# Tile 0's keys and gates of a delta-rule recurrence fetched, and the keys squared, at the end of the stage before

## The edit

At the end of `layers`, the sync queue loads the first tile's keys of groups 0 to 6 (of 8) right after the last pair's transpose and ahead of the stores of the pair before it; the gates' logits are loaded before the final waits on stores. POOL squares and sums these seven groups' keys after its last work in `layers`, ACT takes the root and DVE adds 1e-6 and inverts. After the barrier only group 7's keys are loaded and squared. The gates are opened in another order (the factor of v first). v's groups 0 to 3 are scaled by DVE, 4 to 7 by POOL. Step 0 has no product with k, no reduction, no decay and no difference (the state is zero); the state matmul of step 0 starts the accumulation, and the clearing memset and matmuls are gone. q and k have tensors of their own; keys and gates of slot 0 lie in memory kept from the earlier stage.

```diff
+                def load_keys(i, slot):
+                    if isinstance(i, int) and i == NP - 1:
+                        sp.wait_ge(mix_copied, done(NP - 1))
+                        for g in range(G - 1):
+                            src = d["qkv"][1, 0, g * (B // G):(g + 1) * (B // G)].rearrange("b (h e) t -> (b h) (e t)", h=NH)
+                            sp.dma_start(ahead.k[:, g].rearrange("p e t -> p (e t)"), src).then_inc(ahead.k_loaded[g], 16)
-                turns(sp, [(turn_xn, 2), (turn_x2, 0), (store_qkv, 3), (store_gates, 2), (store_hidden, 1)], NP)
+                turns(sp, [(turn_xn, 2), (load_keys, 2), (turn_x2, 0), (store_qkv, 3), (store_gates, 2), (store_hidden, 1)], NP)
+                sp.wait_ge(ab_stored, stored_to(2 * NP))
+                for kind, to in ((0, ahead.alpha), (1, ahead.beta)):
+                    sp.dma_start(to, d["ab"][kind].rearrange("(g b) h t -> (b h) g t", g=G)).then_inc(ahead.ab_loaded, 16)
...
+                pool.wait_ge(mix_turned, done(NP - 1))
+                for g in range(G - 1):
+                    pool.wait_ge(ahead.k_loaded[g], 16)
+                    k = ahead.k[:, g].rearrange("p e t -> p (e t)")
+                    steps(nc.gpsimd.tensor_tensor(squares, k, k, ALU.mult))
+                    for rows_left in (DH // 2, DH // 4, DH // 8):
+                        n = rows_left * TB
+                        steps(nc.gpsimd.tensor_tensor(squares[:, 0:n], squares[:, 0:n], squares[:, n:2 * n], ALU.add))
+                    nc.gpsimd.tensor_tensor(ahead.sums[:, g], squares[:, 0:TB], squares[:, TB:2 * TB], ALU.add).then_inc(k_summed, 1)
...
+                dve.wait_ge(k_rooted, 1)
+                nc.vector.tensor_scalar(ahead.sums[:, 0:G - 1], ahead.sums[:, 0:G - 1], 1e-6, None, ALU.add).then_inc(k_added, 1)
+                dve.wait_ge(k_added, 1)
+                nc.vector.reciprocal(ahead.inv[:, 0:G - 1], ahead.sums[:, 0:G - 1])
...
+                act.wait_ge(k_summed, G - 1)
+                nc.scalar.activation(ahead.sums[:, 0:G - 1], ahead.sums[:, 0:G - 1], ACT.Sqrt).then_inc(k_rooted, 1)
...
-                for g in range(G):
-                    pool.wait_ge(k_loaded[g], 16)
-                    nc.gpsimd.tensor_tensor(o[:, 1, g], qk[:, 0, 1, g], qk[:, 0, 1, g], ALU.mult).then_inc(k_squared, 1)
+                pool.wait_ge(k_loaded, 16)
+                nc.gpsimd.tensor_tensor(o[:, 1, G - 1], keys[0][:, G - 1], keys[0][:, G - 1], ALU.mult).then_inc(k_squared, 1)
...
-                for g in range(G):
+                pool.sem_inc(v_scaled, GC)
+                for g in range(GC, G):
                     pool.wait_ge(v_loaded[g], 16)
                     scale_v(0, g, 0)
+                pool.wait_ge(v_opened, 1)
...
-                nc.scalar.activation(k_scale[:], k_scale[:], ACT.Exp, scale=-1.0).then_inc(ab_opened, 1)
-                nc.scalar.activation(alpha[:], alpha[:], ACT.Sigmoid).then_inc(ab_opened, 1)
-                nc.scalar.activation(v_scale[:], v_scale[:], ACT.Sigmoid).then_inc(ab_opened, 1)
+                nc.scalar.activation(v_scale, v_scale, ACT.Exp, scale=-1.0).then_inc(ab_opened, 1)
+                nc.scalar.activation(k_scale, k_scale, ACT.Sigmoid).then_inc(ab_opened, 1)
+                nc.scalar.activation(alpha, alpha, ACT.Sigmoid).then_inc(ab_opened, 1)
...
+                            if isinstance(tb, int) and tb == 0 and opening and st == 0:
+                                if x == 1:
+                                    scale_first_k(1)
+                                dve.sem_inc(prod[x], 1)
+                                dve.sem_inc(red[x], 1)
+                                continue
...
+                nc.vector.tensor_tensor(v[:, 0, 0:GC], v[:, 0, 0:GC],
+                                        v_scale[:, 0:GC, 0:TB].rearrange("p g (a t) -> p g a t", a=1).broadcast_to([P, GC, DH, TB]),
+                                        ALU.mult).then_inc(v_opened, 1)
```

More of the change, by code:

```diff
@@ L115, in __init__ @@
         self.wp_whole = whole[:, 2 * H2 * H:2 * H2 * H + NW]
+class Ahead:
+    def __init__(self, s, sems, mixed_sb, dims):
+        T, TB, DH, G = dims["T"], dims["TB"], dims["D"] // dims["NH"], dims["B"] * dims["NH"] // P
+        whole = mixed_sb[:].rearrange("p h b r m -> p (h b r m)")
+        n, m = G * DH * TB, G * T
+        self.k = whole[:, 0:n].rearrange("p (g e t) -> p g e t", g=G, e=DH)
+        self.alpha = whole[:, n:n + m].rearrange("p (g t) -> p g t", g=G)
+        self.beta = whole[:, n + m:n + 2 * m].rearrange("p (g t) -> p g t", g=G)
+        norms = s.sb("norms", [P, 2, G, TB])
+        self.sums, self.inv = norms[:, 0], norms[:, 1]
+        self.spare = norms[:].rearrange("p k g t -> p k (g t)")
+        self.sems = sems
+        self.k_loaded, self.ab_loaded = sems.sems("k_loaded", G - 1), sems.sem("ab_loaded")
 ROW_SCALE, WEIGHT_MAX = 1024.0, 16384.0
@@ L540, in _, with layers @@
                                 ALU.subtract).then_inc(shrunk, 1)
-def layers(nc, d, dims, mixed_sb, halves):
+def layers(nc, d, dims, mixed_sb, halves, ahead):
     B, T, D, M, H = dims["B"], dims["T"], dims["D"], dims["M"], dims["H"]
@@ L760, in _ @@
                              (shift_x3_again, 1), (add_output_bias, 2)], NP)
+                steps = Steps(pool, k_step)
+                squares = mix[:].rearrange("p s h m -> p (s h m)")
+                pool.wait_ge(mix_turned, done(NP - 1))
[7 more added lines that the diff above has]
+                    nc.gpsimd.tensor_tensor(ahead.sums[:, g], squares[:, 0:TB], squares[:, TB:2 * TB], ALU.add).then_inc(k_summed, 1)
+                    pool.wait_ge(k_summed, g + 1)
             @block.vector
@@ L1073, in _, with delta_scan @@
                            (project_first, 3), (summed, 2), (turn_modes, 0), (project_rest, 3)], NP)
-def delta_scan(nc, d, dims, kept, qs):
+def delta_scan(nc, d, dims, ahead, kept, qs):
     B, T, NH, TB, D = dims["B"], dims["T"], dims["NH"], dims["TB"], dims["D"]
@@ L1095, in delta_scan @@
         ident = s.sb("ident", [P, P])
-        qk = s.sb("qk", [P, SLOTS, 2, G, DH, TB])
+        s.held, ahead.sems.held = s.held + ahead.sems.held, []
+        q = s.sb("q", [P, SLOTS, G, DH, TB])
+        keys = [ahead.k, s.sb("k", [P, G, DH, TB])[:]]
         v = s.sb("v", [P, SLOTS, G, DH, TB])
         o = s.sb("o", [P, SLOTS, G, DH, TB])
-        alpha = s.sb("alpha", [P, G, T])
-        v_scale = s.sb("v_scale", [P, G, T])
-        k_scale = kept[:].rearrange("p (g t) -> p g t", g=G)
+        alpha, k_scale = ahead.alpha, ahead.beta
+        v_scale = kept[:].rearrange("p (g t) -> p g t", g=G)
         half = s.sb("half", [P, G])
@@ L1119, in delta_scan @@
         late = Constants(kept, dims)
-        stage = v_scale[:].rearrange("p g t -> p (g t)")
+        stage = k_scale.rearrange("p g t -> p (g t)")
         tern = stage[:, 0:H2 * D].bitcast(INT32)
@@ L1157, in delta_scan, with tile_of @@
         LATE, LAST = NTB - 1, TB - 2 * SEG
[L1159 to L1162, removed]
+        early_q = Sq[:, 1].rearrange("p e t g d -> p (e t g d)")[:, 0:2 * G * TB].rearrange("p (n g t) -> p n g t", n=2, g=G)
+        first_factor = ahead.sums
         def groups(x):
             return slice(x * GC, (x + 1) * GC)
+        def tile_of(kind, slot):
+            return (q[:, slot], keys[slot], v[:, slot])[kind]
         def over_d(kind, slot, gs, t):
-            return qk[:, slot, kind, gs, :, bass.ds(t, 1)].broadcast_to([P, gs.stop - gs.start, DH, DH])
+            return tile_of(kind, slot)[:, gs, :, bass.ds(t, 1)].broadcast_to([P, gs.stop - gs.start, DH, DH])
         def last_step(tb, sg, st, slot):
@@ L1203, in _ @@
                     sp.sem_inc(o_stored[slot], 16 * G)
-                for kind, to in ((0, alpha), (1, v_scale)):
-                    sp.dma_start(to[:], d["ab"][kind].rearrange("(g b) h t -> (b h) g t", g=G)).then_inc(ab_loaded, 16)
+                last = d["qkv"][1, 0, (G - 1) * BG:G * BG].rearrange("b (h e) t -> (b h) (e t)", h=NH)
+                sp.dma_start(keys[0][:, G - 1].rearrange("p e t -> p (e t)"), last).then_inc(k_loaded, 16)
                 sp.dma_start(half[:], d["half"][:, 0:G]).then_inc(loaded, 16)
@@ L1277, in _ @@
                 pool.sem_inc(factored, G)
-                for x in range(2):
-                    last = nc.gpsimd.memset(uk[x][:], 0.0)
-                last.then_inc(cleared, 1)
+                pool.wait_ge(k_loaded, 16)
+                nc.gpsimd.tensor_tensor(o[:, 1, G - 1], keys[0][:, G - 1], keys[0][:, G - 1], ALU.mult).then_inc(k_squared, 1)
                 pool.wait_ge(loaded, 32)
-                for g in range(G):
-                    pool.wait_ge(k_loaded[g], 16)
-                    nc.gpsimd.tensor_tensor(o[:, 1, g], qk[:, 0, 1, g], qk[:, 0, 1, g], ALU.mult).then_inc(k_squared, 1)
-                pool.wait_ge(ab_ready, 2)
+                pool.wait_ge(ab_ready, 1)
                 def fold(p, levels):
@@ L1317, in scale_k @@
                     pool.wait_ge(factored, done(p))
```

(89 more changed lines are left out.)

39 lines of the change are left out of this document (16 added, 23 removed).

## The computation

```python
q = silu(short_conv(x @ Wq + bq, q_conv)).reshape(B, S, h, d);  q = q / (norm(q) + 1e-06)
k = silu(short_conv(x @ Wk + bk, k_conv)).reshape(B, S, h, d);  k = k / (norm(k) + 1e-06)
v = silu(short_conv(x @ Wv + bv, v_conv)).reshape(B, S, h, d)
alpha, beta = sigmoid(x @ Wa + ba), sigmoid(x @ Wb + bb)
def _step(Sst, inputs):
    q_t, k_t, v_t, a_t, b_t = inputs
    Sk = einsum('bhde,bhe->bhd', Sst, k_t)
    update = b * einsum('bhd,bhe->bhde', v_t - a * Sk, k_t)
    Sst = a * Sst + update
    return Sst, einsum('bhde,bhe->bhd', Sst, q_t)
S0 = zeros((B, h, d, d))
```

## Where the time went without the edit

| what | value |
|---|---|
| median of three runs | 3762.24 us |
| the profiled execution: its time, its span | 3765.64 us, 3763.8 us |
| busy over the span: PE, DVE, POOL, ACT | 93%, 86%, 66%, 54% |
| last DMA issue of `layers` | 1518.06 us |
| first DMA issue of `delta_scan` (the gates) | 1524.51 us |
| first state matmul of step 0 in `delta_scan` | 1567.23 us |
| POOL's idle time before its first work in `delta_scan` at 1524.77 us | 42.39 us |

### One profiled run, no edit

One profiled execution on the slowest core, in us unless ns is written; L12 is line 12 of the kernel. 1 busy time (PEld: TensorE's weight loads), 2 busy tenths in 40 slices (PEclk: granted clock), 3 DMA queues, 4 the chain that ended last, 5 costly groups with the idle time before them and its releaser, 6 DMA issues. The chain is left out here.

```text
span 3763.8 us, 60269 instructions
## 1 busy us (share of the span) xinstructions
PE 3507.5 (93%) x14607; PEld 2219.5 (59%) x14607; DVE 3229.6 (86%) x4426; ACT 2038.6 (54%) x4223; POOL 2478.2 (66%) x2914
## 2 busy tenths in 40 slices
PE   6868999999999998499999999999999999999698
PEld 5655565656565654255555555555555555566587
DVE  7754777877787877799999999999999999999598
ACT  3215777767777766444454554544445454445574
POOL 6713535353535452588888888888888888776574
PEclk9989999999999999799999999999999999999899
DMA  5522646464645465400110211101111111100895
GB/s 159 159 64 52 125 102 126 100 124 102 124 102 119 107 120 108 130 25 25 45 33 20 48 33 34 39 25 48 33 34 33 27 47 38 31 0 0 263 307 169
DMA packets 780662, 308.68 MB, mean 82 GB/s; under 512 B 678049, under 2 KB 718754, under 8 KB 780578
## 3 DMA queue, kind: packets, MB, share of 16 engines
q1 hardware_dynamic: 753282, 284.93, 30.8%
q10 hardware_dynamic: 23200, 18.61, 1.6%
q0 software_dynamic: 4096, 4.20, 0.7%
HBM read 137.80 MB, written 136.31 MB: 73 GB/s over the span
## 5 line engine op out<-in xcount | busy, mean ns | idle before, releaser
L1468 ACT ACTIVATE scan_S<-scan_S,scan_alpha 128x256 f32<-128x256 f32 x2048 | 788.3, 448 | 849.0 <-DVE scan_Sq L1551 539.6
L1341 POOL TENSOR_TENSOR scan_uk<-scan_u,scan_qk 128x512 f32<-128x512 f32 x1024 | 1105.7, 1101 | 78.9 <-POOL scan_u L1331 69.5
L1698 PE MATMUL scan_S<-scan_uk,scan_ident 128*128 128x512 f32 x2048 | 1024.9, 616 | 55.5 <-ACT scan_S L1468 33.6
L1710 PEld LDWEIGHTS scan_p_o<-scan_Sq,scan_ident 128*128 128x128 f32 x4096 | 779.3, 190 | 322.7 <-issue 242.9
L1710 PE MATMUL scan_p_o<-scan_Sq,scan_ident 128*128 128x256 f32 x4096 | 968.0, 379 | 0.0
L1541 DVE TENSOR_TENSOR scan_Sk<-scan_S,scan_qk 128x1024 f32<-128x1024 f32 x512 | 626.1, 1223 | 31.8 <-PE scan_S L1698 31.0
L1545 DVE TENSOR_REDUCE scan_r<-scan_Sk 128x64 f32<-128x1024 f32 x512 | 626.9, 1224 | 17.6
L1698 PEld LDWEIGHTS scan_S<-scan_uk,scan_ident 128*128 128x128 f32 x2048 | 343.8, 188 | 474.3 <-POOL scan_uk L1341 362.3
L1551 DVE TENSOR_TENSOR scan_Sq<-scan_S,scan_qk 128x1024 f32<-128x1024 f32 x512 | 621.4, 1214 | 2.0 <-PE scan_S L1698 1.9
L712 POOL TENSOR_SCALAR lay_vare<-lay_mv 128x4 f32<-128x4 f32 x96 | 49.4, 514 | 606.0 <-DVE lay_mv L784 601.1
L1021 PE MATMUL lay_p_y<-lay_w,lay_hid 128*128 128x256 f32 x2048 | 447.2, 379 | 0.0
(11 more groups left out here) (217 smaller groups left out, 4267.8 us busy)
## 6 DMA issues: line engine op xcount, KB each, us to landing
scratch_qkv<-lay_conv_out SPq DMA_DIRECT2D x378, 128.0 KB, 3.3
scan_qk<-scratch_qkv SPq DMA_DIRECT2D x128, 256.0 KB, 2.7
scratch_residual<-emb_x SPq DMA_DIRECT2D x64, 256.0 KB, 2.1
lay_res<-scratch_residual ACTq DMA_DIRECT2D x32, 512.0 KB, 4.4
scratch_hidden<-lay_h_out SPq DMA_DIRECT2D x32, 512.0 KB, 2.7
scratch_gate<-lay_gate SPq DMA_DIRECT2D x32, 512.0 KB, 3.8
scan_v<-scratch_qkv SPq DMA_DIRECT2D x64, 256.0 KB, 3.7
fin_o<-scratch_o SPq DMA_DIRECT2D x64, 256.0 KB, 4.6
```

What stands on the lines that cost most here:

```text
L1341: nc.gpsimd.tensor_tensor(uk[x][:, gs], us, over_d(1, slot, at, t), ALU.mult).then_inc(uk_ready[x], 1)
L1468: last = nc.scalar.activation(S[x][:, g], S[x][:, g], ACT.Copy, scale=alpha[:, x * GC + g, bass.ds(n, 1)])
L1698: last = nc.tensor.matmul(S[x][:, bank * 2:bank * 2 + 2].rearrange("p g e d -> p (g e d)"), ident[:], uk[x][:, bank * 2:bank * 2 + 2].rear ...
L1710: last = nc.tensor.matmul(p_o[slot][:, 0:2 * G * DH], ident[:], Sq[:, slot, e].rearrange("p t g d -> p (t g d)"), start=(e == 0), stop=(e ...
```

## Forecast, written ahead of the run

The prediction took the gain to be how much earlier step 0's state matmul runs, set against a later barrier at the end of the layers: -10 + 7 = -3 us, 3759 us, with 3749 to 3769 us in 8 cases of 10.

## On the chip

The edit hardly moved the run time (-0.13%).

The changed kernel takes 3759.0 us (3755.56 to 3763.66, median of 20 runs), the kernel before 3765.28 us in its 20 runs: ratio 0.9987, 95% interval 0.9981 to 0.9993. The difference of the medians is 6.3 us. The profiled execution took 3761.54 us, its span is 3759.8 us; busy shares are PE 93%, DVE 86%, POOL 66%, ACT 54%, as before.

What follows compares the result with a forecast made beforehand.

Steps and rivals of the forecast that it cites:

- 10 us gained in the opening of the recurrence: Opening of the scan: step 0's state matmul, at 1567.23 us before, would run at about 1557, 10 us gained.
- 7 us lost at the end of the layers: End of the layers: POOL's squares beside DVE's last convolutions bring the barrier later, expected at +7 us.
- PE's sum of the squares of q would end last: Opening: PE's sum, 8.55 us before, would end at about 1557, after POOL's first outer product is there.
- the clipping of the gates: Opening: at 1534.34 us before, expected 4 us sooner with the gates fetched some 5 us earlier.
- The squares of q: Opening: at 1552.67 us before, they should start near 1544.
- POOL's squares would collide with DVE's last convolutions: End of the layers: POOL's squares and folds, 20 us in all, would run next to nearly unpaused DVE convolutions.
- a full exclusion: End of the layers: DVE and POOL take turns throughout, barrier up to 14 us later; in total 3766 us.
- the end of the squares, with root and reciprocal, hold back the barrier: End of the layers: under full turn-taking squares end near 1533 instead of before 1518, barrier up to 14 us later.
- under-sized: End of the layers: POOL's squaring and folding of keys put at about 2.8 us a group.
- Nothing in the 255 later steps gets cheaper: Recurrence after step 0: no gain in the 255 later steps; only step 0's earlier state matmul counts.

## Review

### Why the prediction came close, and which of its steps missed

The prediction was 3759 us, a gain of 3 us, as the sum of two terms: 10 us gained in the opening of the recurrence and 7 us lost at the end of the layers. Measured was 3759.0 us. That the figures agree is in part luck: the kernel before gave 3762.24 us in its first three runs and 3765.28 us in twenty, so the real gain is 6.3 us, ratio 0.9987 (0.9981 to 0.9993), twice the forecast.

The main cause of the outcome: preparing the first tile early shortens the opening by 8.4 us (42.72 to 34.32 us from the scan's first DMA issue to its first state matmul), and delays that DMA issue by 6.1 us, counted from the transpose of the layers' last pair of sequences; the 4 us that the recurrence got shorter besides come largely from the layout of q and k. The three terms make -6.5 us, beside 6.3 measured.

- That PE's sum of the squares of q would end last in the opening was right: the first state matmul starts as the sum ends, while POOL's outer product began 3.8 us earlier. With v scaled on POOL alone, as before, PE waited 0.67 us for POOL, and the opening grew by only 0.45 us.
- The size of the opening's gain, 10 us, was too large by 1.6 us. Counted from the scan's first DMA issue, the clipping of the gates came 2.3 us sooner (7.57 instead of 9.83 us), not 4: DVE waits there for a small load issued behind the gates, which landed at 1540.13 us, 5.8 us after its issue and 1.3 us after the gates. The squares of q came 7.3 us sooner (20.9 instead of 28.2 us). PE's sum took 9.27 instead of 8.55 us, as PE's granted clock was at half for longer (0.50 in the first 4 us of the sum, 0.65 before), and the 1.7 us that PE had waited for POOL went.
- That POOL's squares would collide with DVE's last convolutions was right, and the 7 us put down for it, half of the 14 us of a full exclusion, were near the 6.1 us measured in all. But the path was another: the prediction had the end of the squares, with root and reciprocal, hold back the barrier. The squares ended at 1527.93 us, ahead of the landing of the last convolution's store at 1531.26 us, and the scan opened 1.7 us behind that landing, in this kernel as in the others, with early squares or without. The squares cost time by slowing the convolutions that feed this store. (The squares were also under-sized: a group took 3.3 us from start to start while DVE mostly stood still, not 2.8.) With the squares moved back behind the barrier the last convolution ended 4.75 us earlier, with the convolutions 2.98 us apart (3.34 once) instead of 3.1 to 4.1 us, and the kernel took 3753.54 us (0.9971, 0.9961 to 0.9982). With the same amount of POOL work added to the kernel before, and nothing else, the scan began 4.4 us later (ratio 1.001, 1.0001 to 1.0019). What the prediction did not see in this term is the other 2.4 us of DVE's delay: the seven fetches stood ahead of twelve stores, and DVE waited for one of those stores before it could write the last pair's first convolution. With the fetches after the stores that wait was gone, yet the scan opened only 0.5 us sooner, as the last store then took 5.7 us to land instead of 3.8.
- "Nothing in the 255 later steps gets cheaper" is the step that failed. q and k were one tensor and are now several. The kernel before with that alone took 3760.67 us (0.9992, 0.9983 to 1.0001), with a recurrence of 1897.0 us instead of 1901.4, as in the changed kernel (1897.2). POOL's gap between the difference and the outer product is 0.015 us shorter in 223 places, and two half-steps out of eight are shorter by 0.05 us together, 2.7 us in all; most of the rest is one delay of 1.8 us that may be chance. This term, forecast at nothing, is the distance between the 3 us forecast and the 6.3 measured; the misses of the other two terms, 1.6 us less gained and 0.9 us less lost, nearly cancel.

On the collision, the Trainium skill ("SBUF — State Buffer", section "Who interferes with whom") says that a DVE instruction with two SBUF inputs contends with a GpSimd instruction that reads SBUF, that whichever starts first has the shared ports for its whole length, and that tensor_reduce never contends on trn2. The traces agree on what contends: two scalar_tensor_tensor of 1.54 us took up to 2.54 us beside POOL's squares and folds, and with the squares moved back reductions lasted 1.02 us beside them, as one did alone. By that rule the best place for POOL's squares is beside reductions or idle time of DVE, and there, with the squares behind the barrier, they cost 1.3 us of opening.

### What to carry to other kernels

Before work is moved into an engine's idle time, look at what its neighbour does there: POOL stood idle for 42 us, and its squares and folds, which ran there from 1497.04 to 1527.93 us, were still not free, since DVE's two-input work beside them was on the path; the squares alone, summed by DVE in its own waits, cost 1.3 us, and the kernel came to 0.9971 of the time before instead of 0.9987. A fetch put ahead of stores on one queue delays whoever waits for those stores; but look for what ends last before the barrier, here the landing of the last store, before that delay is counted as a loss. And a change of layout that comes along with a change of schedule is to be timed by itself: here it was worth 2.7 us by the half-steps and 4.3 us by the whole recurrence in one trace, where the schedule brought 8.4 - 6.1 = 2.3 us.

### What the runs showed of the hardware

- The collision of DVE and POOL shows inside the records, not as idle time: a tensor_scalar of 0.49 us is recorded with 1.04 us beside POOL, and a scalar_tensor_tensor of 0.75 us with up to 1.41 us.
- Splitting work that reads two SBUF operands over DVE and POOL gained little here: POOL's four scalings took 11.24 us where DVE did the other four, and all eight on POOL took 14.13 us. One of POOL's scalings lasted 1.27 us by itself and 3.3 us where a multiplication of DVE overlapped it.
- A gap in a loop changed with how an address is worked out: with k in a tensor of its own, POOL's instruction started 15 ns sooner after the one before in 223 of some 390 places. The trace has a shorter register instruction (ALU_OP of 32 ns instead of FUSED_REGOPS of 46 ns) in its queue 223 times.
- The barrier between the stages followed the landing of the last store by 1.72 to 1.74 us in all seven traces. That store of 128 KB took 3.7 us to land in the changed kernel, 4.7 us in the kernel before, and 5.7 us where neither squares nor fetches slowed the convolutions.
- PE's granted clock was 0.50 in the first 4 us of the sum of squares in the changed kernel (1558 to 1562 us), and 0.65 in the same stretch of the kernel before (1557 to 1561 us), the levels being 1.2 and 2.4 GHz. Before the sum PE had stood idle for 47.72 us in the changed kernel and for 16.72 us in the one before. The windows of both, ahead of the sum and in it (stretch: us, busy and count of PE, PEld, DVE, ACT, POOL, then PE's clock, DMA share, GB/s), first of the changed kernel:

```profile
1540.00:1558.00 18.00, 0.00 (x0) 0.00 (x0) 13.19 (x11) 16.13 (x17) 6.33 (x4) 0.50 0.64 234
1558.00:1562.00 4.00, 3.81 (x9) 3.10 (x10) 4.00 (x2) 0.13 (x1) 4.00 (x2) 0.50 0.00 0
1562.00:1568.00 6.00, 6.00 (x26) 4.99 (x26) 0.45 (x1) 0.50 (x2) 6.00 (x5) 0.96 0.00 0
```

then of the kernel before:

```profile
1550.00:1557.00 7.00, 0.03 (x1) 0.03 (x1) 6.79 (x6) 7.00 (x11) 4.16 (x3) 0.50 0.14 52
1557.00:1561.00 4.00, 4.00 (x12) 3.33 (x13) 3.93 (x3) 1.33 (x4) 4.00 (x3) 0.65 0.00 0
1561.00:1566.00 5.00, 4.52 (x21) 3.63 (x20) 1.19 (x1) 1.98 (x6) 5.00 (x5) 1.00 0.00 0
```
